# In every step of the head loop, the two products for maxima are issued ahead of the scores

## The chip, the cores and the metric

The kernel runs on all 8 cores of one Trainium2 chip. Each core computes 256 of the 2048 tokens by itself, without talking to the others; keys of all 2048 tokens are computed on every core. The metric is the device time of the slowest core in microseconds (us), as the median of several runs.

## The reference, cut to what matters

A layer of multi-head attention with low-rank (latent) queries, keys and values, followed by a gated feed-forward layer, each with a residual and a layer norm. x is 2048 x 128, there are 8 heads, latents are 32 wide.

```python
c_q = x @ W_DQ + b_DQ                      # 2048 x 32
c_kv = x @ W_DKV + b_DKV                   # 2048 x 32
q_c, k_c, v_c = up-projections of c_q, c_kv, c_kv to 8 heads of 128
q_r = c_q @ W_QR + b_QR                    # 8 heads of 32
k_r = x @ W_KR + b_KR                      # 32, shared by the heads
scores = (q_c . k_c + q_r . k_r) / sqrt(160)
attn = softmax(scores)
x = layernorm(x + (attn @ v_c) @ W_O + b_O)
x = layernorm(x + (silu(x @ wg.T) * (x @ wu.T)) @ wd.T)
```

## The kernel before

The up-projections are folded, so that a key is one 64-wide feature vector shared by all heads (32 of the latent, 32 of the rotary part), and only the queries differ by head. A key and a query are each held as a high part (fp32r, which TensorE multiplies in one pass) and a low remainder.

The heart of the kernel is a loop over NG = 32 steps g: 8 heads (hd) of 4 steps (s), g = 4 hd + s. A step of a head treats 4 of the 16 key tiles of 128 keys, against the core's 256 tokens. What happens to a head:

- **Query product.** `queries(hd)` on TensorE (L663) makes the head's queries in `misc`. ScalarE casts them to `q_hh` (L379, and `q_hl`, L382), and VectorE computes the low part of the queries into `q_hl` (`queries_lo`, L493). For heads 3 to 7 this is done in step s = 3, three heads ahead (`queries_in(g)`), that is for g = 3, 7, 11, 15, 19.
- **Products for maxima ("pieces").** The softmax needs a shift by row. `piece(n)` on TensorE (L720) multiplies the high parts only, one tile of 128 tokens by 512 keys, into one of the two banks of `mscore`, in turn. VectorE reduces it to a maximum (`maximum(n)`, L474). There are 8 pieces a head, 64 in all, two in a step ("a pair"), listed by `pieces_at[g]`: 16 are done before the loop, and g = 1 to 24 have a pair each. Piece n waits until the maximum of piece n - 2 is taken (`piece_max`), since it reuses its bank. Pieces belong to a head up to two ahead of the scores; when the 8 maxima of a head are there, VectorE makes its shifts (L479, L486) and a DMA of SyncE (L265) writes them as a row into `q_hm`.
- **Scores.** `scores(g + 1)` on TensorE in step g: for 4 key tiles two products each, L756 and L757, 8 in all, into one of two `score` buffers. The set waits for the exponential of the set two before (`pf_ok`), and the first of a head for the shift row (`row_dma`).
- **Exponential.** ScalarE (L439) from `score` into `p_f`, one of 1.0 us per step. In a step with a query product ScalarE's casts stand behind the exponential of that step.
- **Row sums.** GpSimd adds halves (L342) and folds (L351) of each `p_f`.
- **Context.** In step s = 0 of the next head TensorE contracts the exponentials with the values (`contract`, L765 and L772), and projects the context of the head before that (`project_context`, L828). ScalarE copies the contraction out (L419), and VectorE adds the projection to the residual.

Each engine's order is written out by hand, and an engine does its instructions in that order. In a step g, TensorE's is: the query product if there is one; for s = 1 the pair and then the scores, for the other s the scores and then the pair; for s = 0 the projection and the contraction behind them. VectorE's is: the low part of the queries if there is one (L493), then the maxima of the step's pair, then for s = 0 the residual additions. In step 0 of the whole loop no pieces are left for this place, and it has no scores here.

Of the kernel before, what the change touches and what calls it, by code (L numbers as in the profile page):

```python
# [16 lines left out]
def attention_ffn(nc, x, xT, latw, qw, wqr, vw, ffw, out):  # L17
# [47 lines left out]
    PRE = (2, 4, 6, 8)  # L65
    pieces_at = [[n for n in range(HP + sum(counts[:g]), HP + sum(counts[:g + 1])) if n < PIECES] for g in range(NG)]
# [6 lines left out]
    def queries_in(g):  # L73

        hd, s = STEP[g]
        return hd + Q_EARLY if s == QUERY_STEP and hd + Q_EARLY < HEADS else None

    ctx = ExitStack()
    with ctx:
# [124 lines left out]
        def chunk(c):  # L204
            return slice(c * CH, (c + 1) * CH)
# [7 lines left out]
        def bank(n):  # L213

            return (score[0], score[1], mscore)[n // 2][:, (n % 2) * CH:(n % 2 + 1) * CH]
# [429 lines left out]
        def _(pe):  # L645
# [12 lines left out]
            def queries(hd):  # L658
                if hd < Q_EARLY:
                    weights, latent = wq[:, hd], cq[:, :]  # L660
                else:
                    weights, latent = wq_parts[:, hd - Q_EARLY], cq_parts[:, :]
                nc.tensor.matmul(query_ps(hd), weights.rearrange("p a b -> p (a b)"), latent,  # L663
                                 start=True, stop=True).then_inc(q_ps, 1)
# [18 lines left out]
            def output_bias():  # L683

                for n in range(HEADS):
                    q = slice((n % VG) * R, (n % VG + 1) * R)
                    last = nc.tensor.matmul(bias_out[q, :], bv_sb[:, n:n + 1].to_broadcast([P, R]), wo_sb[:, n, :],
                                            start=(n < VG), stop=(n >= VG), skip_group_check=True)  # L690
                last.then_inc(bias_ps, 1)

            def spread_bias():

                pe.wait_ge(bias_ok, 1)
                nc.tensor.matmul(bias_out, per_row[:, :].to_broadcast([P, P]), bias_sb[:, :],
                                 start=True, stop=True).then_inc(bias_ps, 1)
# [7 lines left out]
            def piece(n):  # L705

                hd, k = divmod(n, HP)
                c, t = divmod(k, TT)  # L710
                tile = hd * TT + t

                pe.wait_ge(qhh_ok, hd + 1)
                if n > 1:

                    pe.wait_ge(piece_max, n - 1)
                if hd == 0:

                    pe.wait_ge(khi_ok, c + 1)
                nc.tensor.matmul(bank(4 + n % 2), q_hh[:, tile * P:(tile + 1) * P], k_hi2[:, chunk(c)],  # L720
                                 start=True, stop=True).then_inc(piece_ok, 1)
# [9 lines left out]
            def scores(g):  # L731

                hd, s = STEP[g]
                if s == 0:

                    if hd:
                        pe.wait_ge(row_dma[hd % 2], (hd + 1) // 2 * TT * 16)
                    else:
                        pe.wait_ge(row_in, 1)
                    if hd < Q_EARLY:  # L740
                        pe.wait_ge(qhm_pool, hd + 1)
                        pe.wait_ge(qhi_ok, hd + 1)
                    else:
                        pe.wait_ge(qhm_ok, hd - Q_EARLY + 1)
                        pe.wait_ge(qhi_late, hd - Q_EARLY + 1)
                    pe.wait_ge(qlo_ok, hd + 1)
                if hd == 0:

                    pe.wait_ge(klo_ok, (s + 1) * NC // STEPS)
                if g > 1:  # L750

                    pe.wait_ge(pf_ok, g - 1)
                for a in range(A):
                    kt = slice((A * s + a) * P, (A * s + a + 1) * P)
                    o = score[g % 2][:, a * T:(a + 1) * T]
                    nc.tensor.matmul(o, k_hi2[:, kt], q_hl[:, head_cols(hd)], start=True, stop=False)  # L756
                    last = nc.tensor.matmul(o, k_lo1[:, kt], q_hm[:, head_cols(hd)], start=False, stop=True)  # L757
                last.then_inc(score_ok, 1)
# [16 lines left out]
            def contract(hd):  # L775


                if hd:

                    pe.wait_ge(ctx_ok, hd)  # L780
                pe.wait_ge(pf_ok, (hd + 1) * STEPS)
                pe.wait_ge(fold_ok, hd * STEPS + 2)
                for r in range(ROUNDS):
                    for q in range(VG - 1):
                        last = keys_times_values(hd, r * (VG - 1) + q)
                    if r == 0:
                        last = keys_times_values(hd, KT - 1)
                    if r == ROUNDS - 1:
                        last.then_inc(pv_ok, 1)
                    if r:  # L790
                        if r > 2:

                            pe.wait_ge(fold_ok, hd * STEPS + r)
                        last = sum_of(hd * STEPS + r - 1)
                last.then_inc(ones_ok, 1)
# [29 lines left out]
            def project_context(hd):  # L825
                pe.wait_ge(ctx_ok, hd + 1)
                for t in range(TT):
                    last = nc.tensor.matmul(outp(hd, t)[:, 0:D], ctx_sb[:, hd, t * P:(t + 1) * P], wvo[:, hd, :],  # L828
                                            start=True, stop=True)
                    if hd < HEADS - 1:  # L830
                        last.then_inc(outp_ok, 1)
                if hd == HEADS - 1:
                    pe.wait_ge(sum_out, 1)
                    for t in range(TT):
                        nc.tensor.matmul(outp(hd, t)[:, D:OC], ctx_sb[SUM:SUM + 1, hd, T + t * P:T + (t + 1) * P],
                                         ones[SUM:SUM + 1, 0:1], start=True, stop=True).then_inc(outp_ok, 1)
# [63 lines left out]
                piece(n)  # L900

            for g, (hd, s) in enumerate(STEP):
                first = s == 1
                if queries_in(g) is not None:

                    if hd > 1:
                        pe.wait_ge(added, (hd - 1) * TT)
                    pe.wait_ge(qlo_ok, hd + Q_EARLY)
                    if hd:
                        pe.wait_ge(qhi_late, hd)  # L910

                    pe.wait_ge(parts_in, 4 * 16)
                    queries(queries_in(g))
                if g == 1:

                    pe.wait_ge(wvo_ok, 2)
                    output_bias()
                if first:
                    for n in pieces_at[g]:
                        piece(n)  # L920
                if g and g + 1 < NG:
                    scores(g + 1)
                if g == 3:
                    spread_bias()
                if not first:
                    for n in pieces_at[g][PRE[3] if g == 0 else 0:]:
                        piece(n)
                if s == PROJECT_STEP and hd > 1:

                    pe.wait_ge(qlo_ok, min(hd + Q_EARLY, HEADS))  # L930
                    pe.wait_ge(qhi_late, min(hd, HEADS - Q_EARLY))
                    project_context(hd - 2)
                if s == PROJECT_STEP and hd:
                    if hd == 1:

                        pe.wait_ge(resid_ok, 1)
                    contract(hd - 1)
# [85 lines left out]
```

## Time and profile before

| | us |
|---|---|
| median of 3 runs | 110.04 |
| lowest and highest run | 109.86, 110.09 |
| the profiled execution, device time | 110.1 |
| its span, slowest core (core 5) | 108.3 |
| spans of the 8 cores | 107.1 to 108.3 |
| TensorE, VectorE, ScalarE, GpSimd busy | 99.7, 67.1, 55.4, 73.2 |

The span goes from the first to the last instruction of a core; the device time has about 1.8 us more around it. Where several instructions of a kind follow one another, a row of the timeline merges them and gives their count. The end of a matmul is modelled and its successor starts before it, so for TensorE the distance between two starts is what an operation takes, not its duration.

### The profile page before, as it was taken

The numbers are of one execution on the slowest core, as the hardware profiler recorded it, in microseconds if no ns is written. First come the engines' busy times: TensorE is split into PE (matmuls) and PEld (weight loads), VectorE is DVE, ScalarE is ACT, GpSimd is POOL, SyncE is SP. The second block draws the span as 40 slices with busy tenths as digits, with TensorE's granted clock in tenths as the row PEclk, the third lists the DMA queues.
The fourth block names the chain that finished last, engine by engine and source line by source line (L and its number), as shares of the span: only waits on it lengthen the run. The fifth ranks groups of instructions, "written<-read, shape, count | busy, mean of one in ns | idle before, by whom it ended". The sixth has DMA issues, their size and how long they took to land.

```text
span 108.3 us, 2333 instructions; the slowest of 8 cores (107.1 to 108.3 us)
## 1 busy us (share of the span) xinstructions
PE 99.7 (92%) x873; PEld 71.5 (66%) x873; DVE 67.1 (62%) x158; ACT 55.4 (51%) x81; POOL 73.2 (68%) x86
## 2 busy tenths in 40 slices
PE   6989999999999999999999999999999999996920
PEld 2344446965795886697598679759867958563910
DVE  5202969387779579569779956965980022954451
ACT  3245572862667497277159329706635838711400
POOL 2027359709999879969969995995999999202020
PEclk9999999999999999999999999999999999999999
DMA  0899700010000000000010000001000000000001
GB/s 7 254 304 296 254 5 6 0 31 0 0 6 0 1 0 6 3 1 0 3 7 3 0 0 0 0 6 1 0 6 0 0 0 0 6 0 0 0 3 48
DMA packets 5983, 3.41 MB, mean 31 GB/s; under 512 B 4273, under 2 KB 5011, under 8 KB 5972
## 3 DMA queue, kind: packets, MB, share of 16 engines
q1 hardware_dynamic: 5784, 2.96, 10.7%
q10 hardware_dynamic: 188, 0.30, 0.9%
q8 instruction: 7, 0.11, 0.4%
q14 instruction: 4, 0.03, 0.1%
HBM read 2.88 MB, written 0.13 MB: 28 GB/s over the span
## 4 chain that ended last, share of the span: by engine, by line
PE 70%; DMA 9%; issue 8%; DVE 7%; SPq 1%; POOLq 1%; POOL 1%; DVEq 0%
PE mscore L720 16%; PE ctx_ps L765 14%; PE score L756 13%; PE score L757 12%; DMA xT_sb<-in_xT 5%; DVE mx_part L474 4%; DMA q_hm<-shift 4%; PE score L656 3%; PE misc L828 3%; PE ctx_ps L678 2%; PE misc L663 2%; PE score L670 1%; SPq L265 1%; PE mscore L772 1%; DVE shift L486 1%
## 5 line engine op out<-in xcount | busy, mean ns | idle before, releaser
L474 DVE TENSOR_REDUCE mx_part<-mscore 128x1 f32<-128x512 f32 x64 | 41.2, 685 | 15.2 <-PE mscore L720 14.6
L342 POOL TENSOR_TENSOR p_half<-p_f 128x512 f32<-128x512 f32 x30 | 38.5, 1282 | 5.3 <-ACT p_f L439 5.3
L439 ACT ACTIVATE p_f<-score 128x1024 f32<-128x1024 f32 x32 | 32.2, 1027 | 14.4 <-PE score L757 13.6
L756 PE MATMUL score<-q_hl,k_hi 128*128 128x256 f32 x128 | 32.4, 288 | 0.5 <-DMA q_hm<-shift 0.5
L757 PE MATMUL score<-q_hm,k_lo 65*128 65x256 f32 x128 | 31.8, 284 | 0.0
L756 PEld LDWEIGHTS score<-q_hl,k_hi 128*128 128x128 f32 x128 | 24.4, 191 | 2.5 <-DMA q_hm<-shift 1.0
L720 PE MATMUL mscore<-k_hi,q_hh 128*128 128x512 f32 x64 | 25.0, 440 | 0.9
L757 PEld LDWEIGHTS score<-q_hm,k_lo 65*128 65x128 f32 x128 | 24.4, 191 | 0.6
L351 POOL TENSOR_TENSOR p_fold<-p_half 128x256 f32<-128x256 f32 x30 | 22.3, 744 | 2.4
L765 PE MATMUL ctx_ps<-p_f,vals 128*32 128x256 f32 x256 | 18.9, 382 | 0.0
L720 PEld LDWEIGHTS mscore<-k_hi,q_hh 128*128 128x128 f32 x64 | 11.0, 189 | 9.3 <-issue 8.5
L765 PEld LDWEIGHTS ctx_ps<-p_f,vals 128*32 128x32 f32 x256 | 9.3, 109 | 6.3 <-DVE resid L575 0.2
L772 PE MATMUL ctx_ps<-p_fold,ones 128*32 128x256 f32 x56 | 13.2, 379 | 0.0
L419 ACT COPY ctx_sb<-ctx_ps 128x512 f32<-128x512 f32 x7 | 4.1, 587 | 14.7 <-PE ctx_ps L772 14.7
L361 POOL TENSOR_TENSOR rstd<-veps,mhalf 128x2 f32<-128x2 f32 x2 | 1.4, 702 | 11.4 <-DVE veps L536 11.4
L648 PE MATMUL mscore<-busy_w 128*128 128x512 bf16 x22 | 7.4, 506 | 1.1 <-DVE per_row L544 1.1
L493 DVE TENSOR_TENSOR q_hl<-misc,q_hh 64x256 fp32r<-64x256 f32 x8 | 3.4, 428 | 6.9 <-ACT q_hh L379 6.8
L299 POOL TENSOR_TENSOR k_lo<-k_f,k_hi 64x512 fp32r<-64x512 f32 x4 | 5.0, 1276 | 3.0 <-ACT k_f L374 3.0
L772 PEld LDWEIGHTS ctx_ps<-p_fold,ones 128*32 128x32 f32 x56 | 6.2, 110 | 0.0
L648 PEld LDWEIGHTS mscore<-busy_w 128*128 128x128 bf16 x22 | 2.5, 120 | 4.6 <-issue 2.5
L521 DVE SCALAR_TENSOR_TENSOR resid<-misc,rden,resid 128x128 f32<-128x128 f32 x14 | 4.3, 347 | 1.5 <-PE misc L828 1.3
L656 PE MATMUL score<-xT_sb,latw_sb 128*128 128x512 f32 x8 | 4.4, 631 | 0.0
(113 smaller groups left out, 95.6 us busy)
## 6 DMA issues: line engine op xcount, KB each, us to landing
xT_sb<-in_xT SPq DMA_DIRECT2D x4, 256.0 KB, 5.8
vw_sb<-in_vw SPq DMA_DIRECT2D x1, 708.0 KB, 8.6
wint<-in_ffw SPq DMA_DIRECT2D x1, 576.0 KB, 9.6
qw_sb<-in_qw ACTq DMA_DIRECT2D x1, 264.0 KB, 4.3
q_hm<-shift SPq DMA_DIRECT2D x14, 0.5 KB, 2.1
den<-ctx_sb SPq DMA_DIRECT2D x14, 0.5 KB, 2.0
resid<-in_x SPq DMA_DIRECT2D x1, 128.0 KB, 8.8
out<-resid SPq DMA_DIRECT2D x2, 64.0 KB, 1.6
```

Of the source, the lines that this page charges most:

```text
L299: nc.gpsimd.tensor_tensor(k_lo1[0:FEAT, chunk(c)], k_f[:, chunk(c)], k_hi2[0:FEAT, chunk(c)], ALU.subtract).then_inc(klo_ok, 1)
L342: nc.gpsimd.tensor_tensor(p_half[g % 4][:, :], p_f[g % NP][:, 0:2 * T], p_f[g % NP][:, 2 * T:4 * T], ALU.add).then_inc(half_ok, 1)
L351: nc.gpsimd.tensor_tensor(p_fold[g % NF][:, :], p_half[g % 4][:, 0:T], p_half[g % 4][:, T:2 * T], ALU.add).then_inc(fold_ok, 1)
L439: nc.scalar.activation(p_f[g % NP][:, :], score[g % 2][:, :], ACT.Exp, scale=SCALE).then_inc(pf_ok, 1)
L474: nc.vector.reduce_max(mx_part[:, hd * TT + t, c:c + 1], bank(4 + n % 2), AX.X).then_inc(piece_max, 1)
L648: nc.tensor.matmul(dst, busy_w[:, :], busy_w[:, 0:1].to_broadcast([P, CH]), start=True, stop=True)
L656: nc.tensor.matmul(bank(c), wk_sb, xT_sb[:, chunk(c)], start=True, stop=True).then_inc(k_ps, 1)
L720: nc.tensor.matmul(bank(4 + n % 2), q_hh[:, tile * P:(tile + 1) * P], k_hi2[:, chunk(c)], start=True, stop=True).then_inc(piece_ok, 1)
L756: nc.tensor.matmul(o, k_hi2[:, kt], q_hl[:, head_cols(hd)], start=True, stop=False)
L757: last = nc.tensor.matmul(o, k_lo1[:, kt], q_hm[:, head_cols(hd)], start=False, stop=True)
L765: return nc.tensor.matmul(ctx_ps[q * R:(q + 1) * R, 0:T], vals[:, kt, :], p_f[g % NP][:, a * T:(a + 1) * T], start=(kt < VG - 1 or kt == K ...
L772: return nc.tensor.matmul(sums_ps(STEP[g][0]), ones[:, :], p_fold[g % NF][:, :], start=(s == 0), stop=(s == STEPS - 1), skip_group_check=True)
```

## The change

The pair of every step goes ahead of the scores in TensorE's order. For s = 1 that was so already. In g = 3 the bias product `spread_bias()` now stands behind the pair too. The orders of the other engines are not touched.

```diff
--- before.py
+++ after.py
@@ -900,7 +900,6 @@
                 piece(n)
 
             for g, (hd, s) in enumerate(STEP):
-                first = s == 1
                 if queries_in(g) is not None:
 
                     if hd > 1:
@@ -915,16 +914,12 @@
 
                     pe.wait_ge(wvo_ok, 2)
                     output_bias()
-                if first:
-                    for n in pieces_at[g]:
-                        piece(n)
+                for n in pieces_at[g][PRE[3] if g == 0 else 0:]:
+                    piece(n)
                 if g and g + 1 < NG:
                     scores(g + 1)
                 if g == 3:
                     spread_bias()
-                if not first:
-                    for n in pieces_at[g][PRE[3] if g == 0 else 0:]:
-                        piece(n)
                 if s == PROJECT_STEP and hd > 1:
 
                     pe.wait_ge(qlo_ok, min(hd + Q_EARLY, HEADS))
```

## Rows read from the trace of the kernel before

**Rows 1.** The page: its first line, and busy us of each engine (share).

```profile
span 108.3 us, 2333 instructions; the slowest of 8 cores (107.1 to 108.3 us)
...
PE 99.7 (92%) x873; PEld 71.5 (66%) x873; DVE 67.1 (62%) x158; ACT 55.4 (51%) x81; POOL 73.2 (68%) x86
```

**Rows 2.** Windows: one head; us, busy us (count) by engine, clock, DMA, GB/s.

```profile
61.27:70.55 9.28, 9.17 (x89) 7.20 (x93) 7.06 (x17) 5.14 (x7) 7.94 (x9) 1.00 0.03 0
```

**Rows 3.** Timeline, TensorE, one head: start us, us, engine, line, operation, shapes, count.

```profile
63.49 0.73 PE L720 MATMUL mscore<-k_hi,q_hh 128*128 128x512 f32 x2
...
64.06 0.28 PE L756 MATMUL score<-q_hl,k_hi 128*128 128x256 f32 x1
...
65.99 0.63 PE L720 MATMUL mscore<-k_hi,q_hh 128*128 128x512 f32 x2
...
66.45 0.28 PE L663 MATMUL misc<-cq_parts,wq_parts 98*128 98x256 f32 x1
...
66.57 0.28 PE L756 MATMUL score<-q_hl,k_hi 128*128 128x256 f32 x1
...
67.54 0.79 PE L720 MATMUL mscore<-k_hi,q_hh 128*128 128x512 f32 x2
...
68.16 0.28 PE L756 MATMUL score<-q_hl,k_hi 128*128 128x256 f32 x1
...
69.13 0.97 PE L720 MATMUL mscore<-k_hi,q_hh 128*128 128x512 f32 x2
...
69.94 0.61 PE L828 MATMUL misc<-wvo,ctx_sb 128*128 128x128 f32 x4
...
70.48 0.85 PE L765 MATMUL ctx_ps<-p_f,vals 128*32 128x256 f32 x11
```

**Rows 4.** Timeline of the same head, VectorE.

```profile
64.03 1.29 DVE L474 TENSOR_REDUCE mx_part<-mscore 128x1 f32<-128x512 f32 x2 [1.07 <-PE mscore L720]
...
66.42 1.29 DVE L474 TENSOR_REDUCE mx_part<-mscore 128x1 f32<-128x512 f32 x2 [0.91 <-PE mscore L720]
...
67.74 0.43 DVE L493 TENSOR_TENSOR q_hl<-misc,q_hh 64x256 fp32r<-64x256 f32 x1
...
68.20 2.65 DVE L474 TENSOR_REDUCE mx_part<-mscore 128x1 f32<-128x512 f32 x4
```

**Rows 5.** Timeline of the same head, ScalarE.

```profile
65.23 1.99 ACT L439 ACTIVATE p_f<-score 128x1024 f32<-128x1024 f32 x2 [0.99 <-PE score L757]
...
67.11 0.37 ACT L379 CAST q_hh<-misc 128x256 fp32r<-128x256 f32 x1
```

**Rows 6.** Timeline, TensorE: head 5, its first pair and its projection.

```profile
72.78 0.73 PE L720 MATMUL mscore<-k_hi,q_hh 128*128 128x512 f32 x2
...
78.89 0.61 PE L828 MATMUL misc<-wvo,ctx_sb 128*128 128x128 f32 x4
```

**Rows 7.** Timeline of the first head, 23.6 to 33.4 us, ScalarE, VectorE and TensorE.

```profile
23.67 0.37 ACT L379 CAST q_hh<-misc 128x256 fp32r<-128x256 f32 x1 [0.35 <-PE misc L663]
...
24.08 0.43 DVE L493 TENSOR_TENSOR q_hl<-misc,q_hh 64x256 fp32r<-64x256 f32 x1 [0.27 <-ACT q_hh L379]
...
26.86 0.28 PE L756 MATMUL score<-q_hl,k_hi 128*128 128x256 f32 x1
...
27.00 1.27 DVE L474 TENSOR_REDUCE mx_part<-mscore 128x1 f32<-128x512 f32 x2
...
29.81 0.39 PE L756 MATMUL score<-q_hl,k_hi 128*128 128x256 f32 x1 [0.29 <-DMA q_hm<-shift]
...
33.36 0.85 PE L765 MATMUL ctx_ps<-p_f,vals 128*32 128x256 f32 x11
```

**Rows 8.** Timeline, start of head 7's scores, ScalarE and TensorE.

```profile
83.00 1.98 ACT L439 ACTIVATE p_f<-score 128x1024 f32<-128x1024 f32 x2 [0.52 <-PE score L757]
...
84.17 0.36 PE L756 MATMUL score<-q_hl,k_hi 128*128 128x256 f32 x1 [0.25 <-DMA q_hm<-shift]
```

**Rows 9.** Windows: a stretch at the kernel's end in which TensorE is idle often.

```profile
98.00:100.00 2.00, 1.16 (x6) 0.52 (x4) 1.15 (x4) 0.52 (x2) 0.32 (x1) 1.00 0.00 0
```

## Prediction

> **What bounds the kernel now.** I read the page's head and busy times first [rows 1]: TensorE is busy 99.7 of 108.3 us. The share of 92% includes the end of the kernel, where little runs, so the loop over heads needs a view of its own. One head, 61.27 to 70.55 us, takes 9.28 us, with TensorE busy 9.17, VectorE 7.06, ScalarE 5.14, GpSimd 7.94, at a granted clock of 1.00 [rows 2]. So TensorE's order sets the pace and the others have slack; what matters is whether a moved product must now wait for them.
>
> Next I laid TensorE's starts of that head in a row [rows 3], t = 0 at 63.49, the pair of products for maxima ("pair") of step s = 1. Then: scores for s = 2 at 0.57, pair of s = 2 at 2.50, query product 2.96, scores for the next head's s = 0 at 3.08, pair of s = 3 at 4.05, scores for s = 1 at 4.67, pair of s = 0 at 5.64, context projection at 6.45, contraction at 6.99, and 2.30 later the next pair of s = 1 (72.78 minus 70.48, [rows 3, 6]). A set of scores takes 0.97 (66.57 to 67.54); an unhindered pair 0.46 (65.99 to 66.45), the query product 0.12.
>
> The same head on VectorE [rows 4]: a pair of maxima takes 1.29, a query's low part 0.43. It does the low part of the queries (67.74) ahead of the maxima of s = 3, and those four maxima (s = 3 and s = 0) follow in one block, 2.65. On ScalarE [rows 5] two exponentials run in 1.99 from 65.23, and the cast that the low part needs starts at 67.11, right behind the exponential of s = 3.
>
> The double buffer of the maxima product ties the two: product n needs maximum n-2. The last maximum of s = 2 ends at 66.42 + 1.29 = 67.71. The second product of s = 3 must wait for it: the scores behind start at 68.16, so the product itself at 68.16 - 0.23 = 67.93, half of the 0.46 being one product. From the end of a maximum to the product it frees is thus about 0.22. Steps s = 3 and s = 0 lose about 0.15 and 0.35 this way today.
>
> **The change, part by part.** Nothing is added or removed. Step 0 of the first head has no products left at this place, and s = 1 already has the pair in front, so 18 of the 24 pairs in the loop (g = 1 to 24) move, those of s = 0, 2, 3. VectorE's, ScalarE's and GpSimd's orders stay. In every s = 2, 3, 0 the pair goes ahead 0.97, and the scores go back 0.46 plus whatever the pair waits.
>
> *Heads 1 to 4, which have a query product in s = 3.* The pair of s = 1 is unchanged: maxima 0.54 to 1.83, scores for s = 2 at 0.57 to 1.54 [rows 3, 4].
> - Pair of s = 2: first product 1.54, the second needs the maximum ending at 1.83, plus 0.22: 2.05. Pair over at 2.28. The scores for s = 3 run 2.28 to 3.25. Today they ended at 2.50.
> - Exponential of s = 3: today the one of s = 2 starts at 65.23, 1.17 after its scores started at 64.06. So 3.25 - 0.97 + 1.17 = 3.45, over at 4.48. The cast starts 0.1 before that end, as today (67.11 against 65.23 + 1.99 = 67.22), and lasts 0.37: over at 4.75.
> - VectorE has done the maxima of s = 2 by about 3.3 (they start 0.43 behind the first product, as 66.42 behind 65.99, and last 1.29) and waits for this cast. It is in-order, so the maxima of s = 3 stand behind. The delay from a cast to the low part can't be read in this head, since VectorE was busy; it was 0.04 where VectorE waited idle (23.67 + 0.37 against 24.08, [rows 7]) and at most 67.74 - 67.48 = 0.26 here. I take 0.04, the row with the same wait. Low part 4.79 to 5.22, maxima of s = 3 from 5.25, ending 5.90 and 6.54.
> - TensorE meanwhile: query product 3.25, pair of s = 3 at 3.37 (its second product, due at 3.60, needs the maximum of 3.3), scores for the next s = 0 from 3.83 to 4.80. Then the pair of s = 0 needs both maxima of s = 3: first product 5.90 + 0.22 = 6.12, second 6.76, over at 6.99. **This is the new wait: 1.3 us for the first product, and 0.4 for the second.** The scores for s = 1 end at 7.96, and the projection starts there instead of at 6.45: +1.51. Today 3.0 us of products (pair, query product, scores, pair, scores) lie between the end of the scores for s = 3 and the pair of s = 0, and cover the chain exponential, cast, low part, maximum; after the change 1.55 us do (query product, pair, scores).
>
> Behind the projection all is as before: exponentials, folds and context copies are ready. GpSimd has more slack (7.94 busy in now 10.8). Four heads: 4 x 1.51 = 6.0.
>
> *Head 0* [rows 7]. The scores for s = 2 start at 26.86, the contraction today at 33.36. The same steps, with the maxima of the preceding pair ending 27.00 + 1.27 = 28.27: second product of s = 2 at 28.50, scores for s = 3 28.74 to 29.71, query product, pair over at 30.29, scores for head 1 to 31.26 (the shift row has landed by 29.81, so today's wait there, 0.29 on TensorE, is covered by the pair), bias product to 31.40. The exponential of s = 3 runs 29.91 to 30.94, cast to 31.20, low part to 31.67, maxima to 32.34 and 32.99, products of s = 0 at 32.56 and 33.21, scores to 34.41 and then the contraction: +1.05.
>
> *Head 5* has no query product. By the same steps the pair of s = 3 ends at 3.81, its maxima at 4.31 and 4.96, the second product of s = 0 starts 5.18, the scores end 6.38; today the projection is at 78.89 - 72.78 = 6.11 [rows 6]: +0.27. Its pairs stand 1.44 apart against VectorE's 1.29, and each is caught by the one before.
>
> *Shift row of head 7.* It is computed behind the pair of s = 0 and its transfer lands at 84.17, where the scores wait [rows 8]. After the change it comes about 0.6 us earlier against TensorE. But those scores also need the exponential of two sets before, which started 83.00 and lasted 1.0, plus 0.2: they wait as long. I take zero; the bound is -0.4.
>
> Sum: 6.0 + 1.05 + 0.27 = 7.3. The profiled execution took 110.1 us, 108.3 of it span and 1.8 around it; it stands 0.06 above the median of 110.04. So 110.1 + 7.3 = 117.4, span 115.6; against the median 117.3.
>
> Bounds of the unsure terms: without the delays of 0.22 behind each maximum a head costs 1.1, head 0 0.8, head 5 nothing, and the shift row's gain may come: 110.0 + 4.4 + 0.8 - 0.4 = 114.8. With 0.26 behind the cast instead of 0.04: +1.1, and 0.4 at head 5: 118.6.
>
> **Rivals.**
> 1. *The cast isn't late, VectorE only pays its own work.* Then maxima of s = 3 start at 4.25 with the low part ahead of them, and the second product of s = 0 starts 5.77: +0.5 a head, total +2.2, 112.2. Against it: ScalarE's row order, cast behind exponential [rows 5]. 5%.
> 2. *Only the order changes.* If the low part stayed out of the way altogether, a head would cost +0.05, head 5 +0.27, head 0 -0.4 (the shift row's wait covered): 110.1. For it: TensorE's work is the same to the nanosecond. 2%, and 2% more that the order doesn't reach the chip as written, also 110.0.
> 3. *Faster.* The pairs are spread evenly, VectorE's block of 2.65 is broken up, both waits for shift rows (0.29 and 0.25 in the rows, some 0.4 each with the late weight load) go, and steady heads cost nothing: 109.2. It decides where the cast ends before 3.4 instead of 4.75; VectorE then never holds a bank longer than a set of scores lasts. 2%.
> 4. *The clock falls in the new waits.* In 98 to 100 us TensorE is busy 1.16 of 2.00 us and the granted clock stays 1.00 [rows 9]; the new wait is of that size. If it fell to 1.2 GHz after each of five waits, the scores, projection and contraction behind (3.8 us at 2.4 GHz) would double: +19, 136. 1%. The Trainium skill, "TensorE: Matmul & The Clock Gate", Part 1, says that activity releases a throttle and that idleness brings the half clock back, which speaks against making TensorE wait; the row sides with an unchanged clock.
>
> **How the numbers follow.** The forecast holds 88%, its own range 114.8 to 118.6. Rounded outward, 114.5 to 118.8, it should hold 84% and leaves all rivals out. A measurement here can tell about 0.2%, 0.2 us. Faster 2%; within 0.2% rivals 2, 4%; slower 88 + 5 + 1 = 94%.
>
> **What would show it.** In the profile after: the period from contraction to contraction near 10.8 in heads 1 to 4, 9.5 in head 5; VectorE idle about 1.35 us before the low part of the queries, released by ScalarE's cast, five times; a gap of 1.3 us ahead of the first product of s = 0; the block of four maxima still in one piece; the clock at 1.00; no wait for the row of head 1. It would be wrong if ScalarE's cast ran before the exponential of s = 3, or the pair of s = 0 started within 0.3 us of the scores before it.

## The result, and the profile after

The changed kernel takes 120.39 us (median of 4 runs: 118.80, 120.36, 120.42 and 126.34) against 109.99 before, +10.4. The ratio of 1.0877 (interval 1.0831 to 1.0923) leaves out executions in which one die as a whole ran behind the other, so it goes by 118.80 and 120.36 (middle 119.6, +9.6); in that of 126.34 the four cores of one die had a granted clock of 0.86 to 0.87, for which this case shows no cause. Slower was forecast, but the time lies above the range of 114.5 to 118.8: +9.6 to +10.4 us where +7.3 was worked out.

The view of all cores comes first (us from first to last instruction, mean granted TensorE clock). Before, the spans were 107.1 to 108.3.

```profile
core 0: 116.5 us, clock 0.985
core 1: 116.5 us, clock 0.985
core 2: 117.1 us, clock 0.982
core 3: 116.9 us, clock 0.984
core 4: 118.6 us, clock 0.961
core 5: 114.9 us, clock 1.000
core 6: 114.8 us, clock 1.000
core 7: 116.9 us, clock 0.985
```

Two cores kept their clock, and their spans are 114.8 and 114.9. The others are 1.6 to 3.8 longer, with a lower clock. So there are two effects, and they can be read apart. The page's line of the granted clock (PEclk, 40 slices of the span, in tenths) shows where on the slowest core, 4:

```profile
span 118.6 us, 2331 instructions; the slowest of 8 cores (114.8 to 118.6 us)
...
PE 105.2 (89%) x871; PEld 73.6 (62%) x873; DVE 66.8 (56%) x158; ACT 55.6 (47%) x81; POOL 73.2 (62%) x86
...
PEclk9999999999999995999999999976999999999995
```

**The order's own cost**, on core 6 with its full clock. TensorE's timeline in head 1, the row of the low part of the queries and of the maxima on VectorE, and ScalarE's cast (columns as in [rows 3]):

```profile
36.01 0.72 PE L720 MATMUL mscore<-k_hi,q_hh 128*128 128x512 f32 x2
...
37.54 0.91 PE L720 MATMUL mscore<-k_hi,q_hh 128*128 128x512 f32 x2
...
39.26 0.28 PE L663 MATMUL misc<-cq_parts,wq_parts 98*128 98x256 f32 x1
...
39.37 0.63 PE L720 MATMUL mscore<-k_hi,q_hh 128*128 128x512 f32 x2
...
39.84 0.28 PE L756 MATMUL score<-q_hl,k_hi 128*128 128x256 f32 x1
...
40.38 0.36 ACT L379 CAST q_hh<-misc 128x256 fp32r<-128x256 f32 x1
...
40.77 0.43 DVE L493 TENSOR_TENSOR q_hl<-misc,q_hh 64x256 fp32r<-64x256 f32 x1 [1.51 <-ACT q_hh L379]
...
41.23 2.63 DVE L474 TENSOR_REDUCE mx_part<-mscore 128x1 f32<-128x512 f32 x4
...
42.07 1.07 PE L720 MATMUL mscore<-k_hi,q_hh 128*128 128x512 f32 x2 [1.10 <-DVE mx_part L474]
...
43.94 0.61 PE L828 MATMUL misc<-wvo,ctx_sb 128*128 128x128 f32 x4
...
44.48 0.85 PE L765 MATMUL ctx_ps<-p_f,vals 128*32 128x256 f32 x11
...
46.78 0.73 PE L720 MATMUL mscore<-k_hi,q_hh 128*128 128x512 f32 x2
```

With t = 0 at 36.01: pair of s = 3 at 3.36 (forecast 3.37), low part at 4.76 (4.79) after VectorE idled 1.51 for the cast, four maxima still in one block of 2.63, pair of s = 0 at 6.06 (6.12) after 1.10 of idle that the profile names (counted from where a set of 0.97 that starts at 39.84 is over, it is 1.26; the forecast's 1.3 counts like that), projection at 7.93 (7.96), next pair of s = 1 at 10.77 (10.80). Contractions start at 33.72, 44.48, 55.24, 65.99, 76.74 and 85.96 on this core: four periods of 10.76, and 9.22 for head 5. Against 9.28 and 8.95 before ([rows 2, 6] and the contraction 0.54 behind the projection) that is 5.9 for the four heads and 0.27 for head 5.

**The clock.** Windows of core 4 (columns as in [rows 2]):

```profile
42.60:44.60 2.00, 1.88 (x11) 1.55 (x12) 1.90 (x4) 0.00 (x0) 1.92 (x3) 0.94 0.00 0
44.60:47.60 3.00, 3.00 (x25) 1.67 (x28) 1.13 (x5) 1.74 (x2) 2.55 (x4) 0.50 0.04 8
47.60:49.00 1.40, 1.40 (x25) 0.66 (x17) 0.00 (x0) 0.00 (x0) 0.33 (x1) 0.93 0.11 1
```

The first window starts with the awaited pair of s = 0 in head 1; TensorE had been idle 1.10 us ahead of it. About 2 us later the clock is at 0.50, 1.2 GHz, and stays there for 3.4 us in which TensorE is busy throughout. It has the same again at 78.5 to 82 us. Core 6 did the same work at 1.00. Work that runs for 3.4 us at half speed is late by half of that, 1.7 us, and cores 0, 1, 2, 3 and 7, with one fall each, are 1.6 to 2.3 longer than cores 5 and 6.

### The profile page after: what moved, and what is told of

It is laid out like the page before. It is cut to its first block, busy times and chain, and to the rows that moved or that the text cites. A ratio compares the mean times of both kernels' runs of the same rounds, so it can differ in the third digit from the quotient of the medians.

```text
span 118.6 us, 2331 instructions; the slowest of 8 cores (114.8 to 118.6 us)
## 1 busy us (share of the span) xinstructions
PE 105.2 (89%) x871; PEld 73.6 (62%) x873; DVE 66.8 (56%) x158; ACT 55.6 (47%) x81; POOL 73.2 (62%) x86
## 3 DMA queue, kind: packets, MB, share of 16 engines
q1 hardware_dynamic: 5784, 2.96, 10.4%
## 4 chain that ended last, share of the span: by engine, by line
PE 73%; issue 11%; DVE 8%; ACT 4%; POOLq 1%; POOL 1%; DVEq 0%
PE ctx_ps L765 17%; PE mscore L720 15%; PE score L756 11%; PE score L757 11%; DVE mx_part L474 5%; PE mscore L648 4%; PE misc L828 3%; PE score L656 3%; ACT p_f L439 2%; PE ctx_ps L678 2%; ACT q_hh L379 1%; DVE q_hl L493 1%; PE misc L663 1%; PE score L670 1%; PE misc L841 1%
## 5 line engine op out<-in xcount | busy, mean ns | idle before, releaser
L720 PE MATMUL mscore<-k_hi,q_hh 128*128 128x512 f32 x64 | 26.3, 450 | 6.2 <-DVE mx_part L474 4.6
L765 PE MATMUL ctx_ps<-p_f,vals 128*32 128x256 f32 x256 | 21.3, 420 | 0.0
L765 PEld LDWEIGHTS ctx_ps<-p_f,vals 128*32 128x32 f32 x256 | 10.1, 120 | 8.0 <-issue 3.0
L772 PE MATMUL ctx_ps<-p_fold,ones 128*32 128x256 f32 x56 | 14.9, 414 | 0.0
L772 PEld LDWEIGHTS ctx_ps<-p_fold,ones 128*32 128x32 f32 x56 | 6.9, 123 | 0.0
L828 PE MATMUL misc<-wvo,ctx_sb 128*128 128x128 f32 x28 | 5.0, 308 | 0.0
```

Of the source, the lines that this page charges most:

```text
L765: return nc.tensor.matmul(ctx_ps[q * R:(q + 1) * R, 0:T], vals[:, kt, :], p_f[g % NP][:, a * T:(a + 1) * T], start=(kt < VG - 1 or kt == K ...
L772: return nc.tensor.matmul(sums_ps(STEP[g][0]), ones[:, :], p_fold[g % NF][:, :], start=(s == 0), stop=(s == STEPS - 1), skip_group_check=True)
```

## Experiments on the wait

Theory A is the prediction's: VectorE's low part of the queries stands ahead of the maxima of s = 3 and waits for a cast behind a now later exponential. Rival B: the pairs are simply too close for two banks.

**Low part behind the maxima.** On VectorE:

```diff
-                if queries_in(g) is not None:
-                    queries_lo(queries_in(g))
                 if s == ROW_STEP and hd and hd + Q_EARLY - 1 < HEADS:
...
                     for n in pieces:
                         maximum(n)
+                if queries_in(g) is not None:
+                    queries_lo(queries_in(g))
                 if s == PROJECT_STEP and hd > 1:
```

> The changed kernel, with VectorE computing the low part of the queries behind the maxima of s = 3 instead of ahead of them. Theory A (the maxima of s = 3 are late because the low part ahead of them waits for ScalarE's cast, which waits for the exponential): the 1.3 us wait ahead of the pair of s = 0 is gone, period from contraction to contraction about 9.4 in heads 1 to 4, time 109.5 to 111, and no fall of the clock inside the loop. Rival B (the pairs are too close for the two banks whatever VectorE waits for): the wait stays, 117 or more.

Measured: 111.12, ratio 1.0088 (1.0064 to 1.0112). Of the change's 8.8% 7.9 are gone. The time lies 0.1 above the expected 109.5 to 111. In the timeline of core 2, head 4, the maxima of s = 3 follow their products at once, the pair of s = 0 comes 1.42 behind that of s = 3, and the low part hides behind them:

```profile
66.71 0.63 PE L720 MATMUL mscore<-k_hi,q_hh 128*128 128x512 f32 x2
...
67.14 1.29 DVE L474 TENSOR_REDUCE mx_part<-mscore 128x1 f32<-128x512 f32 x2 [0.54 <-PE mscore L720]
...
68.13 0.92 PE L720 MATMUL mscore<-k_hi,q_hh 128*128 128x512 f32 x2
...
68.46 0.43 DVE L493 TENSOR_TENSOR q_hl<-misc,q_hh 64x256 fp32r<-64x256 f32 x1
...
68.92 1.29 DVE L474 TENSOR_REDUCE mx_part<-mscore 128x1 f32<-128x512 f32 x2
```

Contractions start at 32.61, 41.94, 51.28, 61.05, 70.39 and 79.61: periods of 9.33, as expected, but 9.77 for head 3. There the next thing is late, VectorE's low part of the feed-forward weights ahead of the maxima of s = 2 (0.94, L582 in this kernel), which delays four maxima:

```profile
55.52 0.94 DVE L582 TENSOR_TENSOR wffn_lo<-wffn,wffn_hi 128x768 fp32r<-128x768 f32 x1
...
56.39 2.62 DVE L474 TENSOR_REDUCE mx_part<-mscore 128x1 f32<-128x512 f32 x4
...
59.08 0.63 PE L720 MATMUL mscore<-k_hi,q_hh 128*128 128x512 f32 x2
```

That is 0.44 of the 0.8 by which this run is above its own runs of the kernel before (110.32), and the expectation had not counted it. In the changed kernel the wait for the cast covers it: in head 3 on core 6 VectorE idles 0.68 for the cast, where it is 1.51 to 1.53 in heads 0, 1, 2 and 4, and the head takes the same 10.75.

In one of the five executions, 112.76, core 3's clock fell, but at 7.4 us, ahead of the loop, in a wait of 1.65 us for input. No clock fell inside the loop.

**One part at a time.** Only s = 0 ahead, and in a second run only s = 2 and 3, with `s != 0` as the condition:

```diff
-                for n in pieces_at[g][PRE[3] if g == 0 else 0:]:
-                    piece(n)
+                ahead = s in (0, 1)
+                if ahead:
+                    for n in pieces_at[g][PRE[3] if g == 0 else 0:]:
+                        piece(n)
...
+                if not ahead:
+                    for n in pieces_at[g][PRE[3] if g == 0 else 0:]:
+                        piece(n)
```

> The changed kernel with the order of before in s = 2 and s = 3; only s = 0 (and s = 1, as ever) has the pair ahead. Theory A: the scores for s = 3 end as early as before, so the chain is on time, but only the pair of s = 3 (no scores) lies between: wait of 0.9 us ahead of the pair of s = 0, +0.97 a head in heads 1 to 5, total +5.5, 115.5, and more if the clock falls. Rival B: the two pairs of s = 3 and s = 0 stand next to each other, so this is the worst order, above 117.4 even at full clock.

> The changed kernel with the order of before in s = 0; the pair is ahead in s = 1, 2, 3. Theory A: chain as late as in the changed kernel, first product of s = 0 at 6.12, but a set of scores more covers it: wait 0.35 and 0.4 instead of 1.3 and 0.4; +0.54 a head in heads 1 to 4, 112.2 to 112.8, clock 1.00 in the loop since no wait is long. Rival B: pairs stand further apart than before, no slower than 110.3.

Measured: 115.58 and 112.78, one execution each. Contractions of the first on core 0 have periods of 10.24 in heads 1 to 4 and 9.9 in head 5, of the second on core 0 9.79: +0.96 and +0.51 for a head, expected 0.97 and 0.54. Together they make 1.47, the whole change's 1.48. Rival B falls with both: it wanted the first above 117.4, and the second no slower than before.

**The cast ahead of the exponential.** On ScalarE:

```diff
             for g, (hd, s) in enumerate(STEP):
+                if queries_in(g) is not None:
+                    queries(queries_in(g))
                 act.wait_ge(score_ok, g + 1)
...
-                if queries_in(g) is not None:
-                    queries(queries_in(g))
```

> The changed kernel, with ScalarE's two casts of the queries ahead of the exponential of s = 3 instead of behind it; VectorE's order as in the changed kernel. Theory A: cast at 3.6 to 3.97 in the head's timetable, low part from 4.0, maxima of s = 3 end 5.1 and 5.75, wait ahead of s = 0 0.5 and 0.4; +0.7 a head instead of +1.5, period 10.0, time 113.3 to 114 at full clock. Rival B (the banks alone): as the changed kernel, 10.8 and 117.4.

Measured: 113.45, one execution, periods of 9.95 to 9.96 on core 2, and 10.12 for head 3. VectorE's order is that of the changed kernel, yet the wait ahead of the pair of s = 0 shrinks from 1.10 to 0.31. In its timeline (core 2, head 2) the cast no longer stands behind the exponential:

```profile
48.13 0.63 PE L720 MATMUL mscore<-k_hi,q_hh 128*128 128x512 f32 x2
...
48.33 0.37 ACT L379 CAST q_hh<-misc 128x256 fp32r<-128x256 f32 x1 [0.81 <-PE misc L663]
...
48.73 0.43 DVE L493 TENSOR_TENSOR q_hl<-misc,q_hh 64x256 fp32r<-64x256 f32 x1 [0.72 <-ACT q_hh L379]
...
48.86 1.93 ACT L441 ACTIVATE p_f<-score 128x1024 f32<-128x1024 f32 x2
...
49.19 2.64 DVE L474 TENSOR_REDUCE mx_part<-mscore 128x1 f32<-128x512 f32 x4
...
50.03 1.07 PE L720 MATMUL mscore<-k_hi,q_hh 128*128 128x512 f32 x2 [0.31 <-DVE mx_part L474]
```

So the low part was moved behind the maxima, the cast ahead of the exponential, and the scores and what covers the wait were moved one step at a time, and each time the wait followed as worked out. The last link, from a maximum to the product that reuses its bank, stayed as it is in all runs; the profile names it in each of these rows.

## Experiments on the clock

Theory C: it falls because TensorE idles ahead of the pair of s = 0. Rival D: it has nothing to do with that. All products stay where the change puts them; TensorE gets filler work into the score buffer that the next scores overwrite:

```diff
+                if s == 0 and 4 <= g <= 20:
+                    pe.wait_ge(pf_ok, g)
+                    warm(score[(g + 1) % 2][:, 0:CH], 4)
                 for n in pieces_at[g][PRE[3] if g == 0 else 0:]:
                     piece(n)
```

> The changed kernel with four filler products (128x512, bf16, into the score buffer that the next scores overwrite) ahead of the pair of s = 0 in heads 0 to 4, that is in the stretch in which TensorE would wait 1.3 us; 0.94 us of work at full clock. Theory C (the clock falls because TensorE waits there): the same waits of VectorE, but no fall of the clock inside the loop on any core, spans of all cores within 0.5 us of 114.8, time 116.5 to 117.4. Rival D (the falls have nothing to do with the wait): falls on several cores as before, spans 116.5 to 118.6, time 119 to 120.5. If the filler itself got in the way, every core would be longer by the same amount at a clock of 1.00.

Measured: 117.77, ratio 1.0685 (1.0662 to 1.0707) where the changed kernel has 1.0877. More work, and 1.8% faster than without it. Of 32 spans (8 cores, 4 executions) none has a mean clock under 0.989. They are 114.1 to 116.1, so some are up to 1.3 above 114.8 where 0.5 was expected, and the time is 0.4 above the expected range; this chip's kernel before is 0.3 slower too (110.32). The period is still 10.77 (44.76 to 55.53): the filler takes 1.0 us of the wait and 0.23 is left.

```profile
41.09 1.04 PE L648 MATMUL score<-busy_w 128*128 128x512 bf16 x4
...
42.36 1.07 PE L720 MATMUL mscore<-k_hi,q_hh 128*128 128x512 f32 x2 [0.23 <-DVE mx_part L474]
```

Then two fillers, and beside them the changed kernel again:

> The run with four filler products, with two: 0.47 us of work, so TensorE still waits 0.85 us in one piece and 0.2 more. Theory C: period unchanged at 10.76; whether the clock still falls tells how long an idle stretch it takes here: with a wait of 0.9 us (the run with only s = 0 ahead) no core fell in the loop, so I expect none or few, 117.3 to 118.5. Rival D: falls as in the changed kernel, 119 and more.

> The changed kernel once more on this chip, beside the run with two fillers, to see how often the clock falls when all its waits are open. Theory C: on most executions at least one core falls once, slowest core 1.7 to 4 us above the fastest, 119 to 120.5, while the cores that keep 1.00 have spans of 114.8. Rival D': the falls were that chip's or that hour's; then 117.4 here.

Measured: 117.77, ratio 1.0660 (1.0633 to 1.0687), with idle stretches of 0.65 instead of 1.10, and again no clock under 0.988 in 32; the changed kernel 120.53, ratio 1.0888 (1.0841 to 1.0936), with a mean clock of 0.985 or less in 22 of 32 (a clock of 0.987 to 0.99 stands in the kernel before too, from the idle end). The median span of those is 117.4, of the rest 115.3, and the slowest core of an execution reaches 117.5 to 119.0. So 117.8 is the time of the order and some 2.8 the clock's, since the kernel ends with its unluckiest core.

In the two profiled executions of the changed kernel there are ten falls on 16 cores. All begin 1.3 to 2.0 us after the start of a pair that TensorE had awaited for 1.10 us; the shorter waits, 0.88 in head 0 and up to 0.41 in head 3, have none behind them. Without the change a fall is rare: in 38 executions of the kernel before with all cores on record, two had one core with a low clock (0.954 and 0.963), against all eight of the changed kernel.

Is it the one long piece of idling, or how much TensorE idles in all? The order was changed in one head alone, and in a second run in another, with (18, 19, 20):

```diff
+                ahead = s == 1 or g in (14, 15, 16)
```

> The changed order in one head alone (g = 14, 15, 16; s = 1 as ever), the order of before in all others. Theory A: that head takes 10.8 instead of 9.3, the others 9.3: +1.5, 111.8 where no clock falls. Theory C: the one long wait is enough for the clock to fall on some cores in some executions, there about 1.7 to 2 us more, none twice: slowest core up to 113.8. Rival D'' (the clock falls only because the loop as a whole is less busy, 89% instead of 92%): no fall with one wait, 111.8 in every run.

> The changed order in one other head alone (g = 18, 19, 20), the order of before elsewhere. In the run with g = 14, 15, 16 VectorE's low part of the feed-forward weights had split that head's wait in pieces of 0.4 us, so no clock fell though the head lost the same 1.5 us. Here the wait should be in one piece of 1.10 us of idle, as in three heads of the changed kernel, where some 10 of 48 such waits in two profiles were followed by a fall. Theory A: +1.5 again, 111.5 where no clock falls. Theory C, by the piece: some cores fall once (a fifth of 32, six or so) to a mean clock of 0.985 or less, and spans there are 1.7 us longer; median 111.5 to 113.5. If no core falls in four executions, one long wait by itself is not enough and the loop's repeated waits are needed.

Measured: 111.4, ratio 1.0142 (1.0113 to 1.0170), and 112.89, ratio 1.0234 (1.0176 to 1.0291). Both heads lose the expected 1.5 us. In the first no clock fell in 32 (none under 0.988), in the second 13 of 32 are at 0.985 or less, twice the six that were expected, with a median span of 110.9 against 109.4. In its profile the clock fell on five cores, each time 1.3 to 2.0 us behind the wait, on core 5 from 71.2 to 74.7 us. The idling ahead of the pair of s = 0 in TensorE's timeline, first run (core 3) then second (core 5), and windows of the second behind it:

```profile
60.22 1.07 PE L720 MATMUL mscore<-k_hi,q_hh 128*128 128x512 f32 x2 [0.40 <-DVE mx_part L474]
```

```profile
69.83 1.06 PE L720 MATMUL mscore<-k_hi,q_hh 128*128 128x512 f32 x2 [1.10 <-DVE mx_part L474]
```

```profile
73.00:75.00 2.00, 2.00 (x25) 0.99 (x28) 1.13 (x5) 0.29 (x1) 1.55 (x2) 0.58 0.00 0
75.00:76.00 1.00, 1.00 (x24) 0.40 (x16) 0.00 (x0) 0.00 (x0) 0.44 (x1) 1.00 0.08 1
```

In head 3 the low part of the feed-forward weights spreads the same loss over two pairs, and the longest piece of idling that the profile names is 0.4 us; in head 4 it is 1.10. The expectation of the first had overlooked that, and had it stayed the only one, it would have spoken for the rival that only the loop's whole share counts.

> The run with only s = 0 ahead once more, timed: waits of 0.9 and 0.4 us a head in six heads, as against 1.3 and 0.4 in five. TensorE loses 1.0 us a head here, 1.5 in the changed kernel. If the length of the idle stretch decides on the clock, none or few cores fall, 115.4 to 115.9 in every run; if it is the share of idle time in the loop, this kernel (5.5 us lost) should show falls nearly as often as the changed one (7.3 lost), and a median near 117.

Measured: 115.82, ratio 1.0540 (1.0520 to 1.0560), no clock under 0.988 in 32. This kernel idles in pieces of 0.71 in heads 1 to 4, in its first execution (core 3) as in this one:

```profile
39.58 0.43 DVE L493 TENSOR_TENSOR q_hl<-misc,q_hh 64x256 fp32r<-64x256 f32 x1
...
40.87 1.06 PE L720 MATMUL mscore<-k_hi,q_hh 128*128 128x512 f32 x2 [0.71 <-DVE mx_part L474]
```

It loses 5.9 us in all without a fall, where one head's 1.5 us in one piece brings 13. One reservation: these 32, and the 32 with 0.40, were timed on another chip than the 32 of the changed kernel with 22 falls. But an execution with 0.71 on a third chip had no fall on 8 cores either, and the 0.65 of the two fillers had none in 32 on the very chip of those 22. Waits between 0.88 us (none of 16) and 1.10 were not tried, and why only some cores fall behind the same wait stays open.

**A better order?** The kernel before, with the low part behind the maxima:

> The kernel before, TensorE's order untouched, with VectorE computing the low part of the queries behind the maxima of s = 3. The maxima of s = 3 start about 0.23 earlier, so the second product of s = 0 waits 0.12 instead of 0.35: 0.2 us a head in heads 0 to 4. But in the head where VectorE also makes the low part of the feed-forward weights (0.94 us) that may come to light. Expected 109.0 to 109.6 against 110.0. If the low part ahead of the maxima cost nothing in the kernel before, no difference.

Measured: 110.39, ratio 1.0009 (0.9988 to 1.0029): a miss, no difference. Its periods on core 1 are 9.20 instead of 9.28. From the pair of s = 0 to the projection it is 0.64 instead of 0.81, but from there to the contraction 0.64 instead of 0.54. The projection must wait for the low part, since both use `misc`, and the profile names this wait at its weight load (core 1, head 3; PEld is TensorE's weight load):

```profile
60.03 0.52 PEld L828 LDWEIGHTS misc<-wvo,ctx_sb 128*128 128x128 f32 x4 [0.21 <-DVE q_hl L493]
```

The periods alone would make some 0.3 to 0.4 us in all; that it doesn't show in the time is not explained. No order that was run beats the kernel before.

## Why the prediction was wrong

- **TensorE bound, others with slack:** right [rows 1, 2].
- **Heads 1 to 4, +1.51 each:** +1.48 measured, by the forecast mechanism, each start within 0.06 us in head 1. VectorE's idle time ahead of the low part is 1.51 (forecast 1.35). Head 3 comes to the same sum, but by two shorter waits, as the low part of the feed-forward weights, which the forecast left out, stands in between.
- **Head 0, +1.05:** from the scores for s = 2 (26.11 on core 6) to the contraction (33.72) 7.61 against 6.50 [rows 7]: +1.11.
- **Head 5, +0.27:** +0.27.
- **Shift row of head 7, zero:** right. The wait stays, and now the profile names the exponential:

```profile
90.69 0.36 PE L756 MATMUL score<-q_hl,k_hi 128*128 128x256 f32 x1 [0.25 <-ACT p_f L439]
```

- **Sum, +7.3 to 117.4:** +7.4 (117.77 with fillers, on chips where the kernel before took 110.3 to 110.4). That is the order's cost, and it was right.
- **Rival 4, the clock, 1% and "the row sides with an unchanged clock":** this step failed. The sum put the clock at nothing, and it cost 2.1 to 2.8 us more. Its condition, a wait of this size, was what the forecast itself produced, and the clock fell on some core in all eight executions. Its price was wrong as well: five falls on a core and 3.8 us each, where a core has none, one or two, at about 1.5 to 2 us, and the slowest of eight counts. Missing was a rival of "one or two falls on some core", +1.5 to +4. What the prediction set against its row, that idleness brings the half clock back, is what the runs show.

The row it leaned on [rows 9] is one core's, and its idle time is in short pieces: the profile names 0.39 and 0.45 us. A wait of 1.3 us in one piece is not of that size, though the sum over 2 us is. Other cores of the same execution already showed a fall, in a mean clock of 0.987 to 0.989. Windows of core 3 of the kernel before, behind its last products:

```profile
102.00:104.00 2.00, 1.21 (x11) 1.02 (x10) 1.38 (x7) 0.00 (x0) 0.00 (x0) 1.00 0.02 4
104.00:106.00 2.00, 0.00 (x0) 0.00 (x0) 0.92 (x5) 0.00 (x0) 0.69 (x1) 0.92 0.00 0
106.00:108.00 2.00, 0.00 (x0) 0.00 (x0) 0.00 (x0) 0.00 (x0) 0.00 (x0) 0.50 0.22 66
```

The clock drops in the idle stretch behind the last products. It cost nothing, as no product follows, so it was easy to pass over. The Trainium skill's page "TensorE: Matmul & The Clock Gate", in the section "A second HAM failure mode: psum-queue depth-cycling", tells of a kernel in which TensorE idles briefly between groups of products, often enough for the clock to swing between its two levels. The changed kernel agrees with it, at stretches of 1.10 us, and a single one was enough; the runs with 0.71, 0.65 and 0.4 us don't show it.

## What to carry to other kernels

Before moving work ahead on one engine, follow what the delayed work feeds, through every engine's own order, back to the moved work: here a set of scores 0.75 us later came back as 1.5, because it passed an exponential, a cast and a subtraction that stood ahead of the maxima. And when a change makes TensorE wait, price the clock too: look at all cores' clocks and at the idle stretches already there, take the time of the slowest core, and cut the wait in pieces or fill it if it can't be avoided (here both kept the clock at 1.00 in the loop).

## What was not expected of the hardware

Work added in a wait made the kernel faster, 120.53 to 117.77 on one chip, with the same period from contraction to contraction. One idle stretch of 1.10 us in an otherwise full loop was followed by a half clock of 3.4 us on 13 of 32 cores; stretches of 0.71 us, four to a kernel, on none of 32. The fall came 1.3 to 2.0 us after the wait, in full work, and at different heads on different cores of one execution.
